# Local layers: value products that load the values and move the turned softmax weights, in four 64 by 64 pieces, with weights divided before they are turned

## The chip, the cores and the metric

One core of one Trainium2 chip. The time is the device time of one execution in microseconds (us), from the runs shown; shorter is better. Engines are named as in the profile: PE (TensorE matmuls), PEld (TensorE weight loads), DVE (VectorE), ACT (ScalarE), POOL (GpSimd), SP (SyncE, which issues DMAs).

## The reference, cut to what matters

The program runs four stages on 2 x 1024 tokens of width 128: a gated delta rule, six local layers, a windowed attention and a mixture of columns. The change touches the local layers alone. Each of the six does local attention with 16 heads of width 64 and windows of 32 tokens (each window attends to itself and the window before), and then a gated feed-forward:

```python
q, k = l2norm(q) * qs, l2norm(k) * ksc          # then rotary tables
sim = einsum('bhwie,bhwje->bhwij', q, k2) * 8.0  # 32 queries by 64 keys a window
attn = softmax(where(mask, -max, sim), -1)
out = einsum('bhwij,bhwje->bhwie', attn, v2)
y = out.reshape(b, n, 1024) @ Wo
h = a * gelu(gate) @ W2 + b2                     # (a, gate) = layernorm(x) @ W1 + b1
```

Everything is fp32, but for the mask, which is bf16.

## The kernel before

The 2048 tokens are 16 tiles of 128; six layers make 96 tiles. `local_layers` is one loop over n, software-pipelined: each of the five engines runs through the same n with its own list of pieces, and semaphores tie them. In iteration n TensorE does, in this order:

- the second projection of q and k of tile n+2 (`project`, L1254; four of 512 columns a tile, spread over the iteration), the masks of tile n, `output(n-2)` (L1364), the scores of tile n (L1288, 64 matmuls of 64 rows by 32 columns),
- `turn_probs(n-1)` (L1305): eight transposes of the exponentials of tile n-1, half 1 first; half 0 waits for h_rdy, which DVE's `add_back(n-2)` gives (L1715, L1716),
- the third projection, then `values(n-1)` (L1332): for each of 8 pairs of heads, 4 windows and 2 heads, the turned weights (64 keys by 32 queries) are loaded and the values (64 keys by 64) are moved, into 32 partitions of bank O[e],
- `turn_qk(n+1)` (L1358) twice, the fourth projection, `project_v(n+1)` (L1266) into both banks O, `turn_qk(n+1)` twice more, the first projection of tile n+3, and last `turn_outputs(n-1)` (L1345): eight transposes of oS through the banks T.

DVE does the four ropes of tile n+2 (L1673, L1679 and a sum L1683 each), `soft_shift(n)` (L1688 maximum, L1692 subtraction), `keep_outputs(n-1)` (L1708: two products of O by the reciprocal sums, into oS), and `sums(n)` (L1697, and L1700 the reciprocal). ACT does the squares (L1522), the exponentials (L1535), the copies of turned weights (L1528), queries and keys (L1557), values (L1566) and, as the last of an iteration, of the turned outputs (`keep_oT`, L1543). POOL adds the two rope parts (L1844), computes inverse roots on 36 columns (L1883 to L1890) and scales (L1853). SP spreads the values of tile n+1 over `vw` with six or eight DMAs (L1206 and on).

Four tiles are a group for the feed-forward, whose pieces fall on iterations by n mod 4: 0 has gates and linears (L1395, L1400) with the gelu on ACT, 1 has `narrow` (L1405) and the turning in of a group, 2 has the moments on DVE (L1722, L1726), 3 has DVE's L1741, ACT's normalising (L1584) and the copy of the turned norm (L1577). Where a matmul is fp32 it stands in the trace as two instructions.

Of the kernel before, what the change touches and what calls it, by code (L numbers as in the profile page):

```python
# [1082 lines left out]
def local_layers(nc, x, h0, og, ident, identb, dram):  # L1083

    with ExitStack() as ctx:
# [23 lines left out]
        oS = sb("l_oS", [P, 2, 512])  # L1109
# [40 lines left out]
        s_done, mx_rdy, sd_rdy, e_rdy, rs_sum, rs_rdy = (sem("l_" + s) for s in (  # L1150
            "s_done", "mx_rdy", "sd_rdy", "e_rdy", "rs_sum", "rs_rdy"))
        v_done, v_rdy, vw_rdy = (sem("l_" + s) for s in ("v_done", "v_rdy", "vw_rdy"))
        pT_done, pT_rdy, pv_done, oS_rdy, oT_done, oT_rdy, y_done, h_rdy = (sem("l_" + s) for s in (
            "pT_done", "pT_rdy", "pv_done", "oS_rdy", "oT_done", "oT_rdy", "y_done", "h_rdy"))
# [83 lines left out]
        def _(pe):  # L1238
# [18 lines left out]
            def project_v(m):  # L1257
                if m == 0:
                    pe.wait_ge(w_ld[0], w_need(0))
                    pe.wait_ge(o_x_rdy, NT)  # L1260
                for e in range(2):
                    if m >= 2:
                        pe.wait_ge(oS_rdy, 2 * (m - 2) + e + 1)
# [44 lines left out]
            def values(m):  # L1308
                p, n = m % 2, m + 1
                pe.wait_ge(pT_rdy, 2 * m + 2)  # L1310
                pe.wait_ge(vw_rdy, VW_TOTAL[m])
                pe.wait_ge(v_rdy, 2 * min(n, TILES - 1) + 2)
                if n == TILES:
                    pe.wait_ge(oS_rdy, 2 * m)
# [9 lines left out]
                for pair in range(HP):  # L1324
                    for wd in range(NWIN):
                        for e in range(2):
                            r = slice(DH * e, DH * e + DH)
                            if (wd, e) == (1, 0) or (wd, e) == (3, 1):
                                keys = vn[p][r, e, DH * pair:DH * pair + DH]
                            else:  # L1330
                                keys = vw[p][r, wd, DH * pair:DH * pair + DH]
                            last = pe.matmul(O[e][WIN * wd:WIN * wd + WIN, DH * pair:DH * pair + DH],  # L1332
                                             pT[r, pair, WIN * wd:WIN * wd + WIN], keys, start=True, stop=True,
                                             skip_group_check=True)
                last.then_inc(pv_done, 1)

            def turn_outputs(m):
                pe.wait_ge(oS_rdy, 2 * m + 2)
                for half in range(2):
                    if m + 2 < TILES:  # L1340
                        pe.wait_ge(qkT_rdy, 4 * (m + 2) + half + 3)
                    else:
                        pe.wait_ge(pT_rdy, 2 * m + 2)
                    for i in range(4):
                        last = pe.transpose(T[half][:, P * i:P * i + P], oS[:, half, P * i:P * i + P], ident[:])  # L1345
                    last.then_inc(oT_done, 1)
# [21 lines left out]
            def bank_free(n, bank):  # L1368
# [3 lines left out]
                else:  # L1372
                    pe.wait_ge(oS_rdy, 2 * min(n, TILES) - 1 + bank)
# [71 lines left out]
            for n in range(FIRST_SLOT, LAST_SLOT + 1):  # L1445
# [66 lines left out]
                if has(n - 1):  # L1512
                    turn_outputs(n - 1)

        @block.scalar
        def _(act):
# [13 lines left out]
            def exps(m):  # L1530
                act.wait_ge(sd_rdy, m + 1)
                if m >= 2:
                    act.wait_ge(pT_done, 2 * (m - 1))
                    act.wait_ge(rs_sum, m - 1)
# [75 lines left out]
            for n in range(FIRST_SLOT, LAST_SLOT + 1):  # L1610
# [45 lines left out]
                if has(n - 1):  # L1656
                    keep_oT(n - 1)

        @block.vector
        def _(dve):  # L1660
# [41 lines left out]
            def keep_outputs(m):  # L1702
                dve.wait_ge(pv_done, m + 1)
                dve.wait_ge(rs_rdy, m + 1)
                if m >= 1:
                    dve.wait_ge(oT_done, 2 * m)
                for e in range(2):
                    dve.tensor_tensor(oS[:, e, :].rearrange("p (a d) -> p a d", d=DH), O[e][:].rearrange("p (a d) -> p a d", d=DH),  # L1708
                                      rs[m % 2][:, HP * e:HP * e + HP].rearrange("p (a o) -> p a o", o=1).to_broadcast([P, HP, DH]),
                                      ALU.mult).then_inc(oS_rdy, 1)  # L1710
# [91 lines left out]
            for n in range(FIRST_SLOT, LAST_SLOT + 1):  # L1802
# [24 lines left out]
                if has(n - 1):  # L1827
# [135 lines left out]
def pack_local_weights(Wqkv, q_scale, k_scale, Wo, ln_g, ln_b, W1, b1, W2, b2):  # L1963
# [4 lines left out]
    Wo = Wo.reshape(DEPTH, HP, 2, DH, D).transpose(0, 2, 1, 3, 4)  # L1968
# [733 lines left out]
```

## Time and profile before

| | |
|---|---|
| median of 3 runs | 2593.45 us (2589.08 to 2597.86) |
| profiled execution | 2587.35 us, of which the span 2585.6 |
| busy share of the span | PE 92%, PEld 61%, DVE 73%, ACT 52%, POOL 61% |
| local layers | about 544 to 2170 us of the span |
| granted TensorE clock, whole span | 0.955 |

A busy share is time in which the engine has an instruction under way. Matmuls overlap in the pipeline: what a run of them costs is the time from its first start to the next run's start, which the timeline shows, and not the sum of durations. Idle time is put down to what ended it; "issue" is time for which no semaphore and no engine is to blame.

### The profile page before, as it was taken

The page shows a single profiled execution, that of the slowest core. Times are in us where ns is not written, and L with a number is a line of the kernel's source. Part 1 is how long each engine was busy: PE and PEld are TensorE (multiplying, and loading weights), DVE is VectorE, ACT ScalarE, POOL GpSimd, SP SyncE. Part 2 cuts the span into 40 slices and gives each one's busy share as a digit, 9 for nine tenths or more (in the row PEclk, how much of TensorE's full clock was granted, in tenths as well). Part 3 has the DMA queues.
Part 4 walks back from the last instruction along what each step waited for, and adds up shares of the span by engine and source line. Part 5 has one row for each costly group of instructions (what it writes and reads, how often), then busy time and mean ns, then how long its engine had stood idle before and what let it go on. Part 6 is the DMA issues. An engine that isn't in the chain of part 4 may idle for free. (4 is left out here: it accounts for less than half of the span.)

```text
span 2585.6 us, 101069 instructions
## 1 busy us (share of the span) xinstructions
PE 2377.5 (92%) x42687; PEld 1582.9 (61%) x42687; DVE 1876.0 (73%) x3768; ACT 1352.8 (52%) x2404; POOL 1572.1 (61%) x2965
## 2 busy tenths in 40 slices
PE   6968999789999999999999999999999996799976
PEld 3226888656666666666666666666666664345544
DVE  5863554488888888888888888888888873676615
ACT  3742332245666665666666566565665653255533
POOL 2115565389777877787778877787777770132320
PEclk8987999899999999999999999999999998789977
DMA  1001111222112131213121222122111110000000
GB/s 39 1 14 26 33 26 33 84 92 54 48 52 68 48 86 48 68 52 85 52 60 52 81 61 52 56 71 70 52 44 45 49 52 14 29 4 4 4 1 17
DMA packets 99519, 117.84 MB, mean 46 GB/s; under 512 B 41326, under 2 KB 57598, under 8 KB 98302
## 3 DMA queue, kind: packets, MB, share of 16 engines
q1 hardware_dynamic: 99070, 111.38, 15.8%
q8 instruction: 339, 5.55, 0.9%
q14 instruction: 110, 0.90, 0.1%
HBM read 29.27 MB, written 7.34 MB: 14 GB/s over the span
## 5 line engine op out<-in xcount | busy, mean ns | idle before, releaser
L1844 POOL TENSOR_TENSOR l_rot_a<-l_rot_a,l_rot_b 128x512 f32<-128x512 f32 x384 | 482.1, 1275 | 215.4 <-DVE l_rot_b L1679 215.3
L1254 PE MATMUL l_A<-l_wts,l_H 128*128 128x512 f32 x768 | 394.8, 596 | 7.4 <-DMA l_wts<-in_l_wts 3.3
L1853 POOL TENSOR_TENSOR l_qk<-l_rot_a,l_rn 128x512 f32<-128x512 f32 x384 | 388.3, 1042 | 20.1 <-POOLq L1891 20.1
L1673 DVE TENSOR_TENSOR l_rot_a<-l_A,l_tab 128x512 f32<-128x512 f32 x384 | 259.2, 675 | 164.0 <-ACT l_sq L1522 153.9
L1528 ACT ACTIVATE l_pT<-l_T 128x512 f32<-128x512 f32 x192 | 106.7, 595 | 427.6 <-PE l_T L1305 427.4
L1522 ACT ACTIVATE l_sq<-l_A 128x512 f32<-128x512 f32 x384 | 229.1, 597 | 105.6 <-PE l_A L1254 103.3
L1679 DVE TENSOR_TENSOR l_rot_b<-l_A,l_tab 128x512 f32<-128x512 f32 x384 | 261.1, 680 | 0.0
L1683 DVE TENSOR_REDUCE l_ss<-l_sq 128x8 f32<-128x512 f32 x384 | 259.7, 676 | 0.0
L1358 PEld LDWEIGHTS l_T<-ident,l_qk 128*128 128x128 f32 x1536 | 172.0, 141 | 71.8 <-issue 55.7
L1358 PE MATMUL l_T<-ident,l_qk 128*128 128x128 f32 x1536 | 206.9, 276 | 8.8 <-POOL l_qk L1853 5.4
L1364 PEld LDWEIGHTS l_T<-l_oT,l_wts 128*128 128x128 f32 x1536 | 186.3, 192 | 31.1 <-issue 22.1
L1266 PE MATMUL l_O<-l_wts,l_H 128*128 128x512 f32 x384 | 184.2, 602 | 6.5 <-DVE l_oS L1708 2.9
L1364 PE MATMUL l_T<-l_oT,l_wts 128*128 128x128 f32 x1536 | 187.2, 275 | 1.0 <-ACT l_oT L1543 1.0
L1332 PEld LDWEIGHTS l_O<-l_vw,l_pT 64*32 64x32 f32 x9216 | 129.3, 105 | 94.9 <-ACT l_pT L1528 73.4
L1332 PE MATMUL l_O<-l_vw,l_pT 64*32 64x64 f32 x9216 | 153.5, 225 | 20.1 <-issue 17.6
L2186 ACT ACTIVATE a_pT<-a_t 128x384 f32<-128x384 f32 (+1 forms) x256 | 104.6, 463 | 107.2 <-PE a_t L2078 101.8
L1688 DVE TENSOR_REDUCE l_mx<-l_S 128x16 f32<-128x1024 f32 x96 | 117.6, 1225 | 57.2 <-PE l_S L1288 56.5
L2218 DVE CUSTOM_DVE_ANT_0 a_junk<-a_s,a_mask 128x384 f32<-128x384 f32 (+1 forms) x256 | 121.8, 521 | 47.3 <-PE a_s L2064 46.3
L1332 PE MATMUL l_O<-l_vn,l_pT 64*32 64x64 f32 x3072 | 152.4, 225 | 2.4 <-issue 2.1
L1288 PE MATMUL l_S<-l_kT,l_qT 64*32 64x64 f32 x12288 | 146.7, 225 | 2.0 <-issue 2.0
L1566 ACT ACTIVATE l_vn<-l_O 128x512 f32<-128x512 f32 x192 | 114.5, 597 | 52.5 <-PE l_O L1266 52.2
L1254 PEld LDWEIGHTS l_A<-l_wts,l_H 128*128 128x128 f32 x768 | 120.2, 192 | 32.5 <-issue 26.7
(375 smaller groups left out, 5143.1 us busy)
## 6 DMA issues: line engine op xcount, KB each, us to landing
l_vw<-l_vn SPq DMA_DIRECT2D x384, 128.0 KB
l_vw<-l_vn SPq DMA_DIRECT2D x360, 64.0 KB
l_wts<-in_l_wts SPq DMA_DIRECT2D x18, 650.0 KB, 4.9
c_lower_out<-c_amt SPq DMA_DIRECT2D x16, 384.0 KB, 2.8
l_tab<-in_l_tables SPq DMA_DIRECT2D x6, 1024.0 KB, 5.3
l_wts<-in_l_wts SPq DMA_DIRECT2D x6, 635.5 KB, 4.5
c_inv<-c_bx SPq DMA_DIRECT2D x96, 8.0 KB
result<-x SPq DMA_DIRECT2D x4, 256.0 KB, 2.3
```

What stands on the lines that cost most here:

```text
L1254: pe.matmul(A[j % 2][:], cols(m), w_of(m)[:, C_QKV + 512 * j:C_QKV + 512 * j + 512], start=True, stop=True).then_inc(pq_done, 1)
L1266: pe.matmul(O[e][:], cols(m), w_of(m)[:, C_V + 512 * e:C_V + 512 * e + 512], start=True, stop=True).then_inc(v_done, 1)
L1288: last = pe.matmul(S[WIN * wd:WIN * wd + WIN, HP * e + pair, :], qT[p][r, pair, WIN * wd:WIN * wd + WIN], kT[r, pair, P * p + WIN * wd:P * ...
L1332: last = pe.matmul(O[e][WIN * wd:WIN * wd + WIN, DH * pair:DH * pair + DH], pT[r, pair, WIN * wd:WIN * wd + WIN], keys, start=True, stop=True,
L1358: last = pe.transpose(T[c % 2][:, P * i:P * i + P], qk[:, c, P * i:P * i + P], ident[:])
L1364: last = pe.matmul(T[0][:, 0:P], w_of(m)[:, C_WO + D * two:C_WO + D * two + D], oT[:, two, :], start=(two == 0), stop=(two == HP - 1))
L1522: act.activation(sq[:, j % 2, :], A[j % 2][:], ACT.Square).then_inc(sq_rdy, 1)
L1673: dve.tensor_tensor(rot_a[p][:, j, :].rearrange("p (a d) -> p a d", d=DH), src.rearrange("p (a d) -> p a d", d=DH), table[:, a, t:t + 1, : ...
L1679: dve.tensor_tensor(rot_b[:, j, :].rearrange("p (a e d) -> p a e d", a=8, e=2), swapped, sins.to_broadcast([P, 8, 2, DH // 2]), ALU.mult). ...
L1683: dve.tensor_reduce(ss[p][:, 8 * j:8 * j + 8], sq[:, j % 2, :].rearrange("p (a d) -> p a d", d=DH), AX, ALU.add).then_inc(ss_rdy, 1)
L1844: pool.tensor_tensor(rot_a[m % 2][:, j, :], rot_a[m % 2][:, j, :], rot_b[:, j, :], ALU.add).then_inc(rot_rdy, 1)
L1853: pool.tensor_tensor(qk[:, j, :].rearrange("p (a d) -> p a d", d=DH), rot_a[p][:, j, :].rearrange("p (a d) -> p a d", d=DH), rn[p][:, 8 * ...
```

## The change

- `values` loads the values (64 keys by 64) and moves the turned weights (32 queries). The output comes out already turned, 64 partitions by 32 columns, in one of four pieces of the array: for even pairs head e on rows and columns 64 e, for odd pairs with the columns swapped, and the bank is that of the pair's parity. The order is half 1, then half 0, each behind its own wait for pT_rdy.
- `turn_outputs`, the buffer oS and DVE's `keep_outputs` are gone. `keep_oT` copies O to oT and stands on ACT between the exponentials and the normalising or `keep_qkT`. The banks O are freed by oT_rdy in place of oS_rdy.
- DVE's new `divide(n)` multiplies the exponentials pn by the reciprocal sums, both in SBUF, behind the last rope of the iteration; `turn_probs` waits for it (pn_rdy) in place of e_rdy.
- `output` waits for a copy of turned keys; the rows of Wo are reordered on the host.

```diff
             def turn_probs(m, half):
                 if half == 1:
-                    pe.wait_ge(e_rdy, m + 1)
-                    if m >= 1:
-                        pe.wait_ge(oT_rdy, 2 * m)
-                    else:
-                        pe.wait_ge(qkT_rdy, 8)
+                    pe.wait_ge(pn_rdy, m + 1)
+                    pe.wait_ge(qkT_rdy, 4 * min(m + 2, TILES))
...
             def values(m):
-                pe.wait_ge(pT_rdy, 2 * m + 2)
...
-                for pair in range(HP):
-                    for wd in range(NWIN):
-                        for e in range(2):
-                            ...
-                            last = pe.matmul(O[e][WIN * wd:WIN * wd + WIN, DH * pair:DH * pair + DH],
-                                             pT[r, pair, WIN * wd:WIN * wd + WIN], keys, start=True, stop=True,
-                                             skip_group_check=True)
+                for half in (1, 0):
+                    pe.wait_ge(pT_rdy, 2 * m + 2 - half)
+                    for two in range(2):
+                        for wd in range(NWIN):
+                            for pair in (4 * half + 2 * two, 4 * half + 2 * two + 1):
+                                bank = pair % 2
+                                for e in range(2):
+                                    r, up = slice(DH * e, DH * e + DH), DH * (e if bank == 0 else 1 - e)
+                                    ...
+                                    at = P * (pair // 2) + WIN * wd
+                                    last = pe.matmul(O[bank][up:up + DH, at:at + WIN], keys, pT[r, pair, WIN * wd:WIN * wd + WIN],
+                                                     start=True, stop=True, skip_group_check=True)
...
-            def turn_outputs(m):
-                pe.wait_ge(oS_rdy, 2 * m + 2)
-                ...
...
             def output(m):
                 pe.wait_ge(oT_rdy, 2 * m + 2)
+                pe.wait_ge(qkT_rdy, min(4 * (m + 2) + 3, 4 * TILES))
...
             def keep_oT(m):
                 if m >= 1:
                     act.wait_ge(y_done, m)
+                act.wait_ge(pv_done, m + 1)
                 for half in range(2):
-                    act.wait_ge(oT_done, 2 * m + half + 1)
-                    act.activation(oT[:, 4 * half:4 * half + 4, :].rearrange("p a q -> p (a q)"), T[half][:], ACT.Copy).then_inc(oT_rdy, 1)
+                    act.activation(oT[:, 4 * half:4 * half + 4, :].rearrange("p a q -> p (a q)"), O[half][:], ACT.Copy).then_inc(oT_rdy, 1)
...
                 if has(n):
                     exps(n)
+                if has(n - 1):
+                    keep_oT(n - 1)
                 if group_at(n, 2) is not None:
                     normed(n, group_at(n, 2))
...
-            def keep_outputs(m):
-                ...
+            def divide(m):
+                pn_of = pn[m % 2][:].rearrange("p a e k -> p e a k")
                 dve.wait_ge(rs_rdy, m + 1)
+                dve.tensor_tensor(pn_of, pn_of, rs[m % 2][:].rearrange("p (e a o) -> p e a o", e=2, o=1).to_broadcast([P, 2, HP, 2 * WIN]),
+                                  ALU.mult).then_inc(pn_rdy, 1)
...
-                if has(n - 1):
-                    keep_outputs(n - 1)
                 if has(n):
                     sums(n)
                 if has(n + 2):
                     rope(n + 2, 3)
+                if has(n):
+                    divide(n)
```

## Rows read from the trace of the kernel before

**Rows 1.** Windows, local layers: us, busy PE, PEld, DVE, ACT, POOL; clock, DMA share, GB/s.

```profile
544.00:2170.00 1626.00, 1570.42 (x31095) 1074.03 (x31095) 1348.29 (x2263) 988.16 (x1677) 1251.01 (x2160) 1.00 0.21 58
```

**Rows 2.** Waits over the whole span: us in total, times, longest.

```profile
POOL l_rot_a L1844 <- DVE l_rot_b L1679: 215.3, 121, 3.4
...
PEld l_O L1266 <- DVE l_oS L1708: 61.1, 132, 1.7
...
PE l_O L1332 <- issue: 19.7, 42, 1.5
...
PE l_T L1358 <- POOL l_qk L1853: 5.4, 10, 1.2
```

**Rows 3.** Timeline, PE around the turned outputs and the products.

```profile
1202.25 1.04 PE L1345 MATMUL l_T<-ident,l_oS 128*128 128x128 f32 x8
1203.12 0.59 PE L1395 MATMUL l_O<-l_xnT,l_wts 128*128 128x512 f32 x1
...
1213.05 0.25 PE L1332 MATMUL l_O<-l_vw,l_pT 64*32 64x64 f32 x2
...
1214.46 0.76 PE L1358 MATMUL l_T<-ident,l_qk 128*128 128x128 f32 x5
```

**Rows 4.** Timeline of loads in other stages, and the clock of the second.

```profile
251.34 0.77 PEld L714 LDWEIGHTS c_left<-c_invT,c_u 64*64 64x64 f32 x12 [0.55 <-issue]
...
L714 PEld LDWEIGHTS c_left<-c_invT,c_u x12: 129/135/135, 251.3 to 252.0; 64*64 64x64 f32 x12
...
2508.80 6.90 PEld L2449 LDWEIGHTS m_gat<-m_gw,m_hT 65*128 65x128 f32 x32
...
2508.80:2515.40 6.60, 6.60 (x32) 6.60 (x32) 0.00 (x0) 0.18 (x1) 4.05 (x15) 0.50 0.01 2
```

**Rows 5.** Groups by line: busy us, mean ns of one, idle before.

```profile
L1708 DVE TENSOR_TENSOR l_oS<-l_O,l_rs 128x512 f32<-128x512 f32 x192 | 122.8, 681 | 5.8 <-PE l_O L1332 5.6
...
L1697 DVE TENSOR_REDUCE l_rs<-l_pn 128x16 f32<-128x1024 f32 x96 | 116.1, 1209 | 0.0
```

**Rows 6.** DVE operations with two SBUF inputs beside POOL; durations min/median/max.

```profile
215.43 0.96 DVE L931 TENSOR_TENSOR c_m<-c_tri,logdecay 128x768 f32<-128x768 f32 x1 [1.17 <-PE c_gps L646]
...
215.43 1.05 POOL L986 TENSOR_TENSOR c_bt<-c_bm,c_bx 48x28 f32<-48x28 f32 x1
...
L986 POOL TENSOR_TENSOR c_bt<-c_bm,c_bx x240: 207/259/1091, 181.5 to 455.4; 48x15 f32<-48x15 f32 x16, 48x39 f32<-48x39 f32 x16, 48x55 f32<-48x55 f32 x16, 48x63 f32<-48x63 f32 x16
...
L1741 DVE SCALAR_TENSOR_TENSOR l_shift<-l_mv,l_rn x24: 152/350/1040, 653.3 to 2177.1; 128x4 f32<-128x4 f32 x24
```

**Rows 7.** Timeline from iteration 1 to 2: DVE's ropes, POOL's addition, PE's turned weights.

```profile
1237.58 0.63 DVE L1673 TENSOR_TENSOR l_rot_a<-l_A,l_tab 128x512 f32<-128x512 f32 x1
1238.12 0.68 DVE L1679 TENSOR_TENSOR l_rot_b<-l_A,l_tab 128x512 f32<-128x512 f32 x1
1238.72 0.68 DVE L1683 TENSOR_REDUCE l_ss<-l_sq 128x8 f32<-128x512 f32 x1
1240.53 0.69 DVE L1673 TENSOR_TENSOR l_rot_a<-l_A,l_tab 128x512 f32<-128x512 f32 x1 [1.13 <-ACT l_sq L1522]
...
1238.88 1.27 POOL L1844 TENSOR_TENSOR l_rot_a<-l_rot_a,l_rot_b 128x512 f32<-128x512 f32 x1 [3.07 <-DVE l_rot_b L1679]
...
1245.65 0.66 PE L1305 MATMUL l_T<-ident,l_pn 128*128 128x128 f32 x4
1246.46 0.66 PE L1305 MATMUL l_T<-ident,l_pn 128*128 128x128 f32 x4 [0.15 <-DVE l_H L1716]
```

**Rows 8.** Timeline of an iteration 3, PE behind the products, and ACT.

```profile
1195.71 1.09 PE L1358 MATMUL l_T<-ident,l_qk 128*128 128x128 f32 x8
...
1196.00 1.64 ACT L1584 ACTIVATE l_xn<-l_xt,l_shift,l_rn 128x128 f32<-128x128 f32 x4
...
1199.50 0.60 ACT L1566 ACTIVATE l_vn<-l_O 128x512 f32<-128x512 f32 x1 [0.43 <-PE l_O L1266]
...
1201.73 0.79 ACT L1577 ACTIVATE l_xnT<-l_O,l_wts 128x512 f32<-128x512 f32 x1
```

More of the change, by code:

```diff
@@ L1108, in local_layers @@
         pT = sb("l_pT", [P, HP, P])
-        oS = sb("l_oS", [P, 2, 512])
         oT = sb("l_oT", [P, HP, P])
@@ L1149, in local_layers @@
             "rn_step", "rn_rdy", "qk_rdy", "qkT_done", "qkT_rdy", "kc_rdy"))
-        s_done, mx_rdy, sd_rdy, e_rdy, rs_sum, rs_rdy = (sem("l_" + s) for s in (
-            "s_done", "mx_rdy", "sd_rdy", "e_rdy", "rs_sum", "rs_rdy"))
+        s_done, mx_rdy, sd_rdy, e_rdy, rs_sum, rs_rdy, pn_rdy = (sem("l_" + s) for s in (
+            "s_done", "mx_rdy", "sd_rdy", "e_rdy", "rs_sum", "rs_rdy", "pn_rdy"))
         v_done, v_rdy, vw_rdy = (sem("l_" + s) for s in ("v_done", "v_rdy", "vw_rdy"))
-        pT_done, pT_rdy, pv_done, oS_rdy, oT_done, oT_rdy, y_done, h_rdy = (sem("l_" + s) for s in (
-            "pT_done", "pT_rdy", "pv_done", "oS_rdy", "oT_done", "oT_rdy", "y_done", "h_rdy"))
+        pT_done, pT_rdy, pv_done, oT_rdy, y_done, h_rdy = (sem("l_" + s) for s in (
+            "pT_done", "pT_rdy", "pv_done", "oT_rdy", "y_done", "h_rdy"))
         x_done, x_rdy, st_rdy, mv_rdy, var_rdy, xn_rdy, xnT_done, xnT_rdy = (sem("l_" + s) for s in (
@@ L1262, in project_v @@
                     if m >= 2:
-                        pe.wait_ge(oS_rdy, 2 * (m - 2) + e + 1)
+                        pe.wait_ge(oT_rdy, 2 * (m - 2) + e + 1)
                     elif m == 1:
@@ L1313, in values @@
                 if n == TILES:
-                    pe.wait_ge(oS_rdy, 2 * m)
+                    pe.wait_ge(oT_rdy, 2 * m)
                 if group_at(n, 1) is not None:
@@ L1323, in values @@
                     pe.wait_ge(back_rdy, group_at(n, 5) - (GROUPS - 4) + 1)
-                for pair in range(HP):
-                    for wd in range(NWIN):
-                        for e in range(2):
[L1327 to L1331, printed above, removed]
-                            last = pe.matmul(O[e][WIN * wd:WIN * wd + WIN, DH * pair:DH * pair + DH],
-                                             pT[r, pair, WIN * wd:WIN * wd + WIN], keys, start=True, stop=True,
-                                             skip_group_check=True)
@@ L1335, in values @@
-                last.then_inc(pv_done, 1)
-            def turn_outputs(m):
-                pe.wait_ge(oS_rdy, 2 * m + 2)
[L1339 to L1346, printed above, removed]
+                for half in (1, 0):
[6 more added lines that the diff above has]
+                                    r, up = slice(DH * e, DH * e + DH), DH * (e if bank == 0 else 1 - e)
+                                    if (wd, e) == (1, 0) or (wd, e) == (3, 1):
+                                        keys = vn[p][r, e, DH * pair:DH * pair + DH]
+                                    else:
+                                        keys = vw[p][r, wd, DH * pair:DH * pair + DH]
+                                    at = P * (pair // 2) + WIN * wd
+                                    last = pe.matmul(O[bank][up:up + DH, at:at + WIN], keys, pT[r, pair, WIN * wd:WIN * wd + WIN],
+                                                     start=True, stop=True, skip_group_check=True)
@@ L1372, in bank_free @@
                 else:
-                    pe.wait_ge(oS_rdy, 2 * min(n, TILES) - 1 + bank)
+                    pe.wait_ge(oT_rdy, 2 * min(n, TILES) - 1 + bank)
             def group_in(n, k):
@@ L1511, in _ @@
                     project_delta(1)
-                if has(n - 1):
-                    turn_outputs(n - 1)
         @block.scalar
@@ L1533, in exps @@
                     act.wait_ge(pT_done, 2 * (m - 1))
-                    act.wait_ge(rs_sum, m - 1)
                 act.activation(pn[m % 2][:].rearrange("p a e k -> p e a k"), sd[:].rearrange("p (e a) k -> p e a k", e=2),
@@ L1655, in _ @@
                     keep_delta(3)
-                if has(n - 1):
-                    keep_oT(n - 1)
         @block.vector
@@ L1826, in _ @@
                         add_delta(t)
-                if has(n - 1):
-                    keep_outputs(n - 1)
                 if has(n):
@@ L1967, in pack_local_weights @@
     wts[:, :, C_V:C_WO] = Wqkv[:, :, 2 * INNER:].reshape(DEPTH, P, HP, 2, DH).transpose(0, 1, 3, 2, 4).reshape(DEPTH, P, INNER)
-    Wo = Wo.reshape(DEPTH, HP, 2, DH, D).transpose(0, 2, 1, 3, 4)
+    Wo = Wo.reshape(DEPTH, HP, 2, DH, D)
+    Wo = np.concatenate([Wo[:, 0::2], Wo[:, 1::2, ::-1]], 1)
     wts[:, :, C_WO:C_W1] = Wo.reshape(DEPTH, HP, P, D).transpose(0, 2, 1, 3).reshape(DEPTH, P, HP * D)
```

7 lines of the change are left out of this document (removed).

## Prediction

> **What bounds the kernel now.** I read the table by windows first. In the local layers (544 to 2170 us, 96 tiles, 16.9 us each) TensorE is busy 97% of the time, VectorE 83%, GpSimd 77%, ScalarE 61%, and the granted clock is 1.00, the 2.4 GHz level [rows 1]. So TensorE sets the pace. Next the waits: GpSimd waits 215 us for VectorE, which is slack; TensorE's loads wait 61 us for the VectorE copies of the value products, and its matmuls stand 19.7 us inside those products with no semaphore to blame ("issue") [rows 2]. Last the timeline of one group of four tiles (four loop iterations, some 68 us; I call them iteration 0 to 3 by n mod 4), because the feed-forward pieces make the iterations unequal and a wait can only be seen at its place.
>
> **The change on TensorE.** Removed: eight transposes a tile. They start at 1202.25 and their successor at 1203.12: 0.87 us a tile [rows 3].
> The 64 value products remain 128 load and matmul pairs (fp32 takes two), but a pair now loads 64 columns and moves 32, on 4 pieces of the array instead of 8. Before, 128 pairs take 1213.05 to 1214.46, 1.41 us, 11.0 ns a pair [rows 3]. The new shape is not in the trace. Lower bound: nothing slower than now, 1.41 us. Price by load: 128-column loads with 16 moved columns run 32 in 6.90 us (less one load's 0.33: 212 ns each) at a clock of 0.50 [rows 4], so 106 ns at 1.00 and 53 ns for 64 columns; four pieces loading at once give 13.3 ns a pair, 1.70 us. The other near row, 64 by 64 weights with 64 moved columns on one piece, gives (0.77 - 0.135) / 11 = 58 ns a pair [rows 4], 14.4 ns over four pieces, 1.85 us. With 0.1 for the entry from the full array, an estimate, I take the second: 1.95 us, +0.54. Upper bound: load and move one after the other on a piece, (53 + 27) / 4 = 20 ns, 2.6 to 2.7 us. Of the 0.2 us a tile of "issue" inside these products (19.7 / 96 [rows 2]) I expect half to hide behind the slower stream: +0.44 net.
> Today 128 pairs on two groups of rows run at 11.0 ns a pair [rows 3], so pieces in one group of rows do work at the same time. The Trainium skill says otherwise: by its page "TensorE: Matmul & The Clock Gate" (Part 3, the mechanism) a load overlaps matmuls in flight only if they are in another row group. By that rule a pair of 27 + 53 ns on two groups would be 40 ns, the products 5.1 us a tile before and after; this case's trace disagrees with it, by 1.41 us.
> If TensorE alone counted: (-0.87 + 0.44) x 96 = -41 us.
>
> **VectorE and GpSimd.** Removed: two copies of 681 ns [rows 5], 1.36 us. Added: one multiply of 128x1024, both inputs in SBUF. By the sum over the same array, 1209 ns [rows 5], the multiply is 1.2 us: about even. But it meets GpSimd. At 215.43 a VectorE multiply with both inputs in SBUF (0.96 us) and a small GpSimd operation start together, and the latter takes 1.05 us instead of its median 0.26 [rows 6]: it stands until VectorE is done. The reverse shows at L1741: four elements, both inputs in SBUF, take 0.15 to 1.04 us, median 0.35 [rows 6]; the long ones are those that find GpSimd in an operation. The multiply stands right behind the last rope; GpSimd's 1.27 us addition starts 0.08 us after that rope's second product (1238.80 to 1238.88) and the multiply is ready 0.6 us after it [rows 7], so it waits some 0.7 us, then holds GpSimd's inverse roots for 1.2. Price: VectorE +0.7 a tile, GpSimd +1.1. Bounds: 0 and 0 if they never meet; 1.27 and 1.2 if always at the worst point. GpSimd has 2.2 us of waiting a tile (215 / 96 [rows 2]), so I cost its share at nothing on the path; where TensorE already waits for GpSimd's turned keys (5.4 us in 10 places [rows 2]) it is uncovered, up to 1.1 us a group.
>
> **ScalarE and the order.** It keeps two copies of 0.5 us start to start, now from O, between exponentials and the turned queries; before they closed the iteration. Bank O is now freed by ScalarE. In most iterations that is no later than the VectorE copies were. SP's queue is unchanged: it spreads the values right after ScalarE's copies of them, which come some 0.4 us later, and they are used two iterations on: hidden. The turning of weights now waits for the multiply, but from the last rope's end at 1239.40 to that turn at 1245.65 lie 6.2 us in a short iteration [rows 7], against 1.9: hidden.
>
> **Where the saving goes**, iteration by iteration, shifts against before:
> 1 to 2: VectorE's first rope began at 1240.53 after waiting for ScalarE's square [rows 7]. That square follows a projection that comes 0.4 to 0.5 later. And the last rope, from 1237.58, moves only to 1237.0 (the copies are gone, but ScalarE's two copies delay its square), the sum of squares ends at 1238.85, GpSimd's addition at 1239.6, the multiply at 1240.85. So the first rope is 0.3 late, and with it moments, second rope and L1716, for which TensorE already waited at 1246.46 [rows 7]. In place of -0.43: +0.3.
> 2 to 3: from there +0.44 - 0.87, but the next multiply again pushes the two ropes, and L1716, which was not late before, ends 1 us behind the scores. TensorE goes on at +0.3.
> 3 to 0: ScalarE is full. The normalising at 1196.00 followed the exponentials; now it follows the products' end (their successor started at 1195.71; +0.7 by the shift and the slower products) and two copies (some 1.0): 1197.5. Everything down to the turned norm (L1577, 1201.73 to 1202.52) moves by 0.9, net of the gap of 0.43 and one of 0.18 that close [rows 8]. The gates, at 1203.12 [rows 3], had 0.6 us of slack, just what the turned outputs gave them: +0.35.
> 0 to 1: the slower products hide behind the table load and the exponentials; -0.87, less 0.4 for banks that ScalarE frees late, less 0.2 for the product behind the multiply: -0.1 on the sum so far.
> A group: about +0.25 us; 24 groups: +6 us. Against the profiled execution (2587.35, span 2585.6 and 1.75 around it) that is 2593.4; that execution lies 6.1 us under the median of 2593.45, on which I put the forecast: 2593.45 + 6.5 = 2600 us.
>
> **The rivals.**
> Saved time passes (faster). ScalarE and VectorE catch up because issue stalls leave the products altogether and gaps absorb the rest: of the 41 us some 33 arrive, 2560 us. For it: TensorE 97% busy against 83% [rows 1]. Against: the wait at 1246.46 and the full ScalarE of iteration 3. It decides from the point at which the rope chain is under 0.3 us late. Chance 0.27.
> Load and move don't overlap: 20 ns a pair, 2.65 us, +0.8 a tile more, nearly all on the path: +72, 2665 us. For it: no row with the load longer than the move on several pieces. Against: at 11.0 ns with 8 pieces a piece has 88 ns for 27 + 53, so even now it isn't excluded. Chance 0.08.
> One piece at a time in a group of rows, for loads of 53 ns: 27 ns a pair, 3.4 us, +1.5 a tile more, +150 us, 2750. Against: today's 11.0 ns. Chance 0.02. [...]
> The lock reaches TensorE: each group pays another 1.1 us for late keys: +26, 2622 us (2600 + 22, some slack left). Chance 0.10.
> Nothing moves: the moved work is hidden everywhere and the 0.43 is lost in the same waits: 2593. Chance 0.08.
> My forecast, balance slightly on the slow side, 2585 to 2615: chance 0.45.
>
> **Numbers.** What can be told from no change is 0.3%, 7.8 us. Forecast's case: 0.20 within, 0.25 above. First rival: 0.25 faster, 0.02 within. Nothing moves: 0.07 within, 0.01 faster. The rest slower. Faster 0.26, same 0.29, slower 0.45. Range 2555 to 2645: it takes in the faster rival with a margin, the late keys and half of the non-overlap case, and leaves out under 0.2.
>
> **What would show it.** Products from first start to the next line's start 1.9 to 2.0 us, loads of 64x64 some 135 ns; above 2.4 the overlap is refuted. No L1345, no L1708. The multiply 1.2 us where GpSimd is idle and up to 1.9 where not; the GpSimd operation behind it over 1 us longer than its kind. VectorE's busy time up by some 0.3 to 0.7 a tile, the first rope of an iteration released by VectorE itself instead of ScalarE. TensorE's waits for L1716 grow from iteration 1 to 3, and the gates wait for L1577. TensorE's share of the local layers falls to about 95%. The prediction is wrong if TensorE stays at 97% with the span shorter, or if the products take over 2.4 us.

## The result, and the profile after

The changed kernel takes 2613.38 us, median of 4 runs (2610.99 to 2619.11), the kernel before 2593.3 in the same comparison (4 runs): ratio 1.0091, 95% interval 1.0073 to 1.0108. The forecast was 2600. It is slower by 20 us. Profiled execution: 2613.39, span 2611.7, which is 26.1 more than the span before; 22.8 of them lie between the first masks and the last output of the local layers. The medians and ratios below leave out six executions of E3, E5, E6 and E9 that took 2783.67 to 7657.47 us.

The table by windows over the local layers, with the columns of [rows 1]:

```profile
544.00:2195.00 1651.00, 1556.98 (x30336) 1062.93 (x30335) 1408.69 (x2167) 980.26 (x1680) 1337.37 (x2165) 1.00 0.21 57
```

TensorE is busy 94% of a longer time (97% before), at the same granted clock. VectorE has 60 us more to do, 0.63 a tile, GpSimd 86, 0.90 a tile. Groups by line, with the columns of [rows 5], for what is new:

```profile
L1332 PEld LDWEIGHTS l_O<-l_pT,l_vw 64*64 64x64 f32 x9216 | 192.1, 135 | 89.0 <-issue 69.4
L1332 PE MATMUL l_O<-l_pT,l_vw 64*64 64x32 f32 x9216 | 205.8, 220 | 15.2 <-issue 14.3
L1691 DVE TENSOR_TENSOR l_pn<-l_pn,l_rs 128x1024 f32<-128x1024 f32 x96 | 178.1, 1855 | 0.1
L1826 POOL TENSOR_TENSOR l_rot_a<-l_rot_a,l_rot_b 128x512 f32<-128x512 f32 x384 | 495.7, 1314 | 153.4 <-DVE l_rot_b L1665 153.4
L1865 POOL TENSOR_SCALAR l_ss<-l_ss 128x36 f32<-128x36 f32 x96 | 100.6, 1048 | 8.1
```

The multiply (L1691) takes 1.86 us in the mean, though 1.22 at best. GpSimd's first inverse root (L1865, before L1883 with 0.34 us) takes 1.05. The waits of TensorE's two queues (us in total, times, longest):

```profile
PE l_T L1301 <- DVE l_H L1698: 26.3, 24, 1.6
...
PE l_O L1384 <- ACT l_xnT L1563: 13.2, 24, 0.9
...
PEld l_O L1332 <- issue: 77.6, 95, 1.8
...
PEld l_T L1301 <- DVE l_H L1698: 35.4, 36, 1.8
...
PEld l_O L1384 <- ACT l_xnT L1563: 32.2, 24, 1.4
```

Two waits grew: the turning of weights that waits for VectorE's sum into H, and the gates that wait for ScalarE's turned norm (before, 0.6 us of slack). The loads of the products only seem to wait longer for "issue" (28.2 us before): most of it is another label for the same idle time. These are the other labels at that line, before and after:

```profile
PEld l_O L1332 <- ACT l_pT L1528: 73.4, 96, 1.0
...
PEld l_O L1332 <- DMA l_vw<-l_vn: 19.3, 26, 0.8
```

Together the loads stand 101.6 us there before and 96.9 after, and the matmuls 19.7 us and 22.4 for "issue".

To put a size on each I read off the timeline where each run of matmuls starts, and took the time to the next run's start, as mean over 20 groups of four tiles (tiles 8 to 87). Us a group, with three of the experiments beside it:

| | before | after | no multiply | old products, no multiply | moments later |
|---|---|---|---|---|---|
| turned outputs, 4 | 3.48 | 0 | 0 | 0 | 0 |
| products, 4 | 7.06 | 9.20 | 9.32 | 7.81 | 9.44 |
| turned weights, iteration 2 (H) | 1.61 | 2.30 | 2.30 | 2.25 | 1.01 |
| turned weights, iteration 3 (H) | 0.93 | 1.14 | 0.93 | 0.93 | 1.45 |
| second turned keys, iteration 3 (before the turned norm) | 0.87 | 1.30 | 1.32 | 1.32 | 1.30 |
| projection ahead of the gates, with the wait for L1563 | 0.86 | 1.54 | 1.55 | 1.54 | 1.55 |
| all else | 53.16 | 53.22 | 53.10 | 53.88 | 53.62 |
| group | 67.97 | 68.70 | 68.52 | 67.73 | 68.37 |

So 3.48 us are saved a group, 2.14 go to the products, 0.90 to two waits for H, 1.11 to ScalarE's normalising chain, and 0.06 to all else: +0.73, or 14.7 us in the 20 groups. "All else" holds two shifts that nearly cancel: the scores take 0.38 longer (5.88 to 6.26), the projection of values and the one ahead of it 0.58 less. The groups of a kernel differ among themselves; the standard error of their mean is 0.10 us before and 0.27 after, so two kernels whose group times differ by a few tenths aren't told apart by these times alone.

The first eight tiles, where the pipeline fills, carry another 5.9 us: from the first masks to those of tile 8 it is 120.3 us before and 126.2 after. There TensorE waits for GpSimd's keys; all of this row falls into those tiles:

```profile
PE l_T L1346 <- POOL l_qk L1835: 6.8, 12, 1.5
```

Before, the row is 5.4 us in 10 places [rows 2], 4.3 of them in the first eight tiles.

The wait for H, in the timeline from iteration 1 to 2 (the same tiles as [rows 7]), TensorE, VectorE and GpSimd:

```profile
1255.47 1.88 PE L1253 MATMUL l_A<-l_wts,l_H 128*128 128x512 f32 x4
1257.19 0.59 PE L1273 MATMUL l_S<-l_maskb,identb 128*128 128x512 bf16 x2
...
1261.21 0.66 PE L1301 MATMUL l_T<-ident,l_pn 128*128 128x128 f32 x4
1263.16 0.65 PE L1301 MATMUL l_T<-ident,l_pn 128*128 128x128 f32 x4 [1.29 <-DVE l_H L1698]
...
1255.21 1.93 DVE L1691 TENSOR_TENSOR l_pn<-l_pn,l_rs 128x1024 f32<-128x1024 f32 x1
1257.17 0.69 DVE L1659 TENSOR_TENSOR l_rot_a<-l_A,l_tab 128x512 f32<-128x512 f32 x1
...
1259.26 0.87 DVE L1704 BATCH_NORM_STATS2 l_st<-l_xt 128x6 f32<-128x128 f32 x4
...
1262.81 0.29 DVE L1698 TENSOR_TENSOR l_H<-l_T,l_H 64x128 f32<-64x128 f32 x1
...
1254.78 1.28 POOL L1826 TENSOR_TENSOR l_rot_a<-l_rot_a,l_rot_b 128x512 f32<-128x512 f32 x1 [3.71 <-DVE l_rot_b L1665]
1256.14 1.20 POOL L1865 TENSOR_SCALAR l_ss<-l_ss 128x36 f32<-128x36 f32 x1
```

Two projections start at 1255.47, and the next thing is the mask: the turned outputs no longer stand between them. Of the two, the first (1255.47) feeds the square, the first rope (1257.17), the moments, the second rope and the sum into H (end 1263.10): 7.6 us, while the turning of weights begins at 1261.21. The multiply, 1.93 us long instead of 1.22, starts during GpSimd's addition (1254.78 to 1256.06) and ends at 1257.14, 1.08 behind it; GpSimd's next operation, ready at 1256.14, ends only at 1257.34.

The gates, in an iteration 3 (the one of [rows 8]): ScalarE's queue, then TensorE.

```profile
1210.44 1.06 ACT L1521 ACTIVATE l_pn<-l_sd 128x1024 f32<-128x1024 f32 x1 [0.34 <-DVE l_sd L1678]
1211.59 1.09 ACT L1529 ACTIVATE l_oT<-l_O 128x512 f32<-128x512 f32 x2
1212.56 1.64 ACT L1570 ACTIVATE l_xn<-l_xt,l_shift,l_rn 128x128 f32<-128x128 f32 x4
...
1217.89 0.80 ACT L1563 ACTIVATE l_xnT<-l_O,l_wts 128x512 f32<-128x512 f32 x1
...
1217.12 0.60 PE L1378 MATMUL l_O<-ident,l_xn 128*128 128x128 f32 x4
1217.56 1.02 PE L1253 MATMUL l_A<-l_wts,l_H 128*128 128x512 f32 x2
1218.74 1.98 PE L1384 MATMUL l_O<-l_xnT,l_wts 128*128 128x512 f32 x4 [0.16 <-ACT l_xnT L1563]
```

Two copies of outputs stand ahead of the normalising, which starts 5.42 us behind the scores' end in place of 3.53 (means of 20 groups). The copy of the turned norm ends at 11.15 in place of 9.94, and the gates follow it at 11.21. Before they started at 10.54, 0.6 behind it.

### The profile page after: what moved, and what is told of

Same layout as the page of the kernel before. It is cut to its first block and busy times, and to the rows that moved or that the text cites. A ratio compares the mean times of both kernels' runs of the same rounds, so it can differ in the third digit from the quotient of the medians.

```text
span 2611.7 us, 99341 instructions
## 1 busy us (share of the span) xinstructions
PE 2363.0 (90%) x41919; PEld 1569.4 (60%) x41919; DVE 1934.1 (74%) x3672; ACT 1343.9 (51%) x2404; POOL 1658.9 (64%) x2965
## 5 line engine op out<-in xcount | busy, mean ns | idle before, releaser
L1826 POOL TENSOR_TENSOR l_rot_a<-l_rot_a,l_rot_b 128x512 f32<-128x512 f32 x384 | 495.7, 1314 | 153.4 <-DVE l_rot_b L1665 153.4
L1253 PE MATMUL l_A<-l_wts,l_H 128*128 128x512 f32 x768 | 384.2, 597 | 4.8 <-DMA l_wts<-in_l_wts 3.3
L1332 PEld LDWEIGHTS l_O<-l_pT,l_vw 64*64 64x64 f32 x9216 | 192.1, 135 | 89.0 <-issue 69.4
L1332 PE MATMUL l_O<-l_pT,l_vw 64*64 64x32 f32 x9216 | 205.8, 220 | 15.2 <-issue 14.3
L1332 PE MATMUL l_O<-l_pT,l_vn 64*64 64x32 f32 x3072 | 191.7, 219 | 8.0 <-issue 8.0
L1691 DVE TENSOR_TENSOR l_pn<-l_pn,l_rs 128x1024 f32<-128x1024 f32 x96 | 178.1, 1855 | 0.1
L1332 PEld LDWEIGHTS l_O<-l_pT,l_vn 64*64 64x64 f32 x3072 | 163.9, 135 | 8.3 <-issue 8.2
L1253 PEld LDWEIGHTS l_A<-l_wts,l_H 128*128 128x128 f32 x768 | 125.6, 192 | 63.9 <-issue 58.1
```

The source lines that it names most:

```text
L1253: pe.matmul(A[j % 2][:], cols(m), w_of(m)[:, C_QKV + 512 * j:C_QKV + 512 * j + 512], start=True, stop=True).then_inc(pq_done, 1)
L1332: last = pe.matmul(O[bank][up:up + DH, at:at + WIN], keys, pT[r, pair, WIN * wd:WIN * wd + WIN], start=True, stop=True, skip_group_check=True)
L1691: dve.tensor_tensor(pn_of, pn_of, rs[m % 2][:].rearrange("p (e a o) -> p e a o", e=2, o=1).to_broadcast([P, 2, HP, 2 * WIN]), ALU.mult).th ...
L1826: pool.tensor_tensor(rot_a[m % 2][:, j, :], rot_a[m % 2][:, j, :], rot_b[:, j, :], ALU.add).then_inc(rot_rdy, 1)
```

## The experiments

Each kernel was timed in 5 rounds beside the kernel before. All but E10 start from the changed kernel.

**E1. Normalising first, then the copies of outputs (ScalarE).**

```diff
                     exps(n)
-                if has(n - 1):
-                    keep_oT(n - 1)
                 if group_at(n, 2) is not None:
                     normed(n, group_at(n, 2))
+                if has(n - 1):
+                    keep_oT(n - 1)
```

> The changed kernel with one swap on ScalarE: the two copies of the outputs (keep_oT) stand behind the normalising of the group, not ahead of it. Only iterations of kind 3 (n mod 4 = 3) change. Theory (the gain is given back at three places, one of them the gates waiting for the turned norm, L1577): TensorE's loads no longer wait some 1.3 us 24 times for that copy; the slot from iteration 3 to 0 falls from 19.56 to about 18.9 us, in all 24 x 0.7 = 15 us, so about 2598 (ratio to before 1.002). Rival (the slower products alone make the time): the copies are off the path and the time stays at 2613.

Measured 2603.01 us, ratio 1.0061 (1.0043 to 1.0078), by the ratios 8 us less than the changed kernel, where 15 were expected. The normalising starts at 3.99 behind the scores, the second turned keys of iteration 3 are back at 0.87; the projection ahead of the gates still takes 1.37. ScalarE's order is a third of the loss.

**E2. The multiply ahead of the last rope (VectorE).**

```diff
                     sums(n)
-                if has(n + 2):
-                    rope(n + 2, 3)
                 if has(n):
                     divide(n)
+                if has(n + 2):
+                    rope(n + 2, 3)
```

> The changed kernel with divide(n) ahead of the last rope of the iteration, right behind the reciprocal, in the gap in which VectorE waited for a square and GpSimd for the rope. Theory (the multiply and GpSimd shut each other out, and it pushes the first rope of the next iteration): the multiply takes 1.24 us instead of 1.85 on average, the last rope starts no more than 0.4 us later, the first rope 1 us earlier; TensorE's waits for L1698 fall back from 35 to about 15 us; 10 to 15 us shorter than the changed kernel, about 2601 (ratio 1.003). Rival (slower products alone): no difference, 2613. If the gap is not there, the rope is pushed by 1.25 us, GpSimd's chain with it, and it is slower than 2613.

Measured 2614.32, ratio 1.0098 (1.0076 to 1.012): nothing, although the multiply falls to 1.44 us in the mean, the first inverse root to 0.34 and the turning in iteration 3 to 0.93. The turning in iteration 2 still takes 2.26. **E3** is E1 and E2 together:

> Both edits. Theory: they lie at different iterations, so their gains add: 2598 + 2601 - 2613, about 2586 (ratio 0.997). If they were one and the same wait, 2598.

Measured 2596.43, ratio 1.0033 (1.0021 to 1.0044). Behind E1's order the early multiply is worth 0.3%, by itself nothing. The starts in iteration 3, in us behind the end of the scores (means of 20 groups), show why:

| | before | after | E1 | E2 | E3 |
|---|---|---|---|---|---|
| exponentials | 2.57 | 3.06 | 3.03 | 2.68 | 2.69 |
| normalising | 3.53 | 5.42 | 3.99 | 5.24 | 3.65 |
| gates | 10.54 | 11.21 | 10.77 | 11.12 | 10.53 |

The early multiply brings the exponentials forward by 0.4. With the copies of outputs ahead, the normalising doesn't follow them; only behind E1's order does it, and the gates are back where they were. In tiles 8 to 87 E3 takes 67.97 us a group, as the kernel before; of what is left, 5.8 us lie in the first eight tiles (126.1 us against 120.3).

**E4. The products of before in their old order, all else as changed.**

```diff
-                    for two in range(2):
+                    for pair in range(4 * half, 4 * half + 4):
...
-                                    last = pe.matmul(O[bank][up:up + DH, at:at + WIN], keys, pT[r, pair, WIN * wd:WIN * wd + WIN],
-                                                     start=True, stop=True, skip_group_check=True)
+                                    last = pe.matmul(O[e][WIN * wd:WIN * wd + WIN, DH * pair:DH * pair + DH],
+                                                     pT[r, pair, WIN * wd:WIN * wd + WIN], keys, start=True, stop=True,
+                                                     skip_group_check=True)
```

> The changed kernel with the products in their old shape and order (turned weights loaded, 64x32, values moved, 64 columns, eight pieces) within the new structure: the output is not turned then, so what follows computes with wrong numbers; the time of the products alone is taken back, 2.00 to 1.41 us a tile. The slower-products theory: -0.59 on the path in every one of 96 tiles, -57 us, 2556 (ratio 0.986). My theory: less, since half of it is hidden behind ScalarE and VectorE chains: in iterations 1 and 3 most of it counts (the outputs' copies follow the products), in 0 it is hidden behind the exponentials: about -30 to -40 us, 2578 (ratio 0.994).

Measured 2595.67, ratio 1.0031 (1.0016 to 1.0045). At their fastest the old products save 0.59 us a tile, 57 us; 16 arrive (1.0091 to 1.0031). TensorE's waits for GpSimd's keys grow to 13.3 us, from 6.8.

**E5. No multiply.**

```diff
-                    pe.wait_ge(pn_rdy, m + 1)
+                    pe.wait_ge(rs_rdy, m + 1)
...
-                dve.tensor_tensor(pn_of, pn_of, rs[m % 2][:].rearrange("p (e a o) -> p e a o", e=2, o=1).to_broadcast([P, 2, HP, 2 * WIN]),
-                                  ALU.mult).then_inc(pn_rdy, 1)
+                pass
```

> The changed kernel without the multiply of the exponentials by the reciprocal sums (the turning waits for the reciprocals instead; the outputs stay undivided). VectorE loses 1.85 us a tile. Theory A (the multiply pushes the rope chain, and with it the sum into H for which TensorE's turning waits): those waits (62 us over both TensorE queues) fall back to the 26 us of before, some 0.5 to 1.0 us a group of four tiles, so a ratio to the kernel before of 0.999 to 1.004. Theory B (the multiply is hidden but for the lock on GpSimd; ScalarE's order and the slower products make the loss): 1.006 to 1.009, as with the multiply moved forward.

Measured 2601.51, ratio 1.0034 (1.0021 to 1.0048). The number is that of theory A, the mechanism is not. TensorE still waits for H in iteration 2, here in the waits and the timeline (the same tiles again):

```profile
PE l_T L1301 <- DVE l_H L1695: 25.6, 23, 1.5
```

```profile
1251.51 1.88 PE L1253 MATMUL l_A<-l_wts,l_H 128*128 128x512 f32 x4
...
1259.13 0.66 PE L1301 MATMUL l_T<-ident,l_pn 128*128 128x128 f32 x4 [1.38 <-DVE l_H L1695]
...
1253.20 0.69 DVE L1659 TENSOR_TENSOR l_rot_a<-l_A,l_tab 128x512 f32<-128x512 f32 x1 [1.87 <-ACT l_sq L1509]
...
1258.78 0.30 DVE L1695 TENSOR_TENSOR l_H<-l_T,l_H 64x128 f32<-64x128 f32 x1
```

VectorE stands idle for 1.87 us and the first rope starts 1.69 us behind the projection; the sum into H ends 7.57 behind it. Over 20 groups the mean from that projection's start to H is 7.45 us before, 7.48 after, 7.43 here and 7.43 in E6. In these four kernels the chain has one length, whatever VectorE does ahead of it. So theory A falls for iteration 2 (it holds for iteration 3, 1.14 to 0.93), and a third theory, C, takes its place: the turned outputs were the cover of this chain, and their removal lays it open. Most of what E5 gains lies in the first eight tiles: 118.4 us there in place of 126.2, and only 3.6 us in the 20 groups.

**E6. Old products and no multiply: of the change only the saving and ScalarE's order are left** (the edits of E4 and E5).

> The changed kernel with the value products of before in shape and count (64 keys by 32 queries loaded, 64 columns moved) and no multiply: of the change only its saving (no turned outputs, 0.87 us a tile) and ScalarE's new order are left; the outputs are neither divided nor turned. If the saving arrives whole: 83 us less than before, ratio 0.968. Theory A: all but ScalarE's late normalising (about 0.9 us a group) arrives, 60 us, 0.977. Theory B (other waits of the same chains stand right behind the ones removed): at most half of it, 0.985 to 0.995.

Measured 2583.26, ratio 0.9961 (0.9945 to 0.9977). Both added costs are gone, and of 83 us (0.87 x 96) only 10 arrive. The table says where the 3.48 us a group go: 0.64 to H, 1.13 to ScalarE's chain, 0.75 to the products themselves, though their code is the old one, and 0.72 to the rest. For the products, TensorE's waits at their line in E6, and in E4:

```profile
PE l_O L1330 <- issue: 38.5, 44, 2.3
...
PEld l_O L1330 <- issue: 100.0, 125, 2.4
```

```profile
PE l_O L1330 <- issue: 31.7, 35, 2.3
...
PEld l_O L1330 <- issue: 90.5, 112, 2.4
```

The first pair is E6, the second E4. Before, PE stood there 19.7 us for "issue" [rows 2], 18.8 less than in E6, and PEld, with all its labels, 101.6 against 120.0. The same 256 short instructions (128 loads, 128 matmuls) take 1.81 us a tile in the mean before and 2.05 in E6, with the same fastest run of 1.41.

The DMA records in the kept traces show what the long ones of these stalls are. One DMA queue brings instructions in transfers of 16384 bytes, one for every 250 of TensorE's loads and matmuls. In tiles 8 to 87 of all 14 kernels there are 233 "issue" stalls of over 0.4 us in front of a matmul of the products, and every one of them ends 1.20 to 1.67 us behind the end of such a transfer. At a random moment that holds in 8 of 100 cases, and of TensorE's matmuls that waited as long for a semaphore it holds for 22 of 402. So these are waits for instructions. In tiles 8 to 87 they sum to 11.2 us before, 16.6 after, 21.6 in E4 and 26.7 in E6: that is the 15 us by which the products grew from before to E6.

**E7. Old products, E1's and E2's orders together.**

> The products of before, ScalarE's copies behind the normalising, and the multiply ahead of the last rope, all together in the changed kernel (outputs not turned). By itself the first measured 1.0031 and the other two together 1.0033, against 1.0091 for the changed kernel. If the costs add up on one path: 1.0091 - 0.0060 - 0.0058 = 0.997. If each only uncovers the next wait: 1.001 to 1.003. If the saved turned outputs come through once both are gone: 0.985.

Measured 2589.20, ratio 0.9995 (0.9982 to 1.0008): between adding up (0.997) and giving back (1.001). The "issue" time at the products is the largest of all, 40.9 and 109.8 us in the two queues.

**E8. A second sum in place of the multiply.**

```diff
-                dve.tensor_tensor(pn_of, pn_of, rs[m % 2][:].rearrange("p (e a o) -> p e a o", e=2, o=1).to_broadcast([P, 2, HP, 2 * WIN]),
-                                  ALU.mult).then_inc(pn_rdy, 1)
+                dve.tensor_reduce(rs_again[:].rearrange("p (e a) -> p e a", e=2), pn[m % 2][:].rearrange("p a e k -> p e a k"), AX,
+                                  ALU.add).then_inc(pn_rdy, 1)
```

> The multiply (two inputs in SBUF, 1.24 us where nothing disturbs it, 1.86 in the mean) is replaced by a second sum over the same array (one input, 1.21 us), in the same place with the same semaphores; outputs undivided. Theory L (the meeting with GpSimd costs time on the path): the instruction falls from 1.86 to 1.22 us, GpSimd's additions from 1314 to 1275 ns, and the ratio from 1.009 to 1.004 or less. Theory T (only VectorE's time at that place matters, or nothing of it): 1.007 to 1.010.

Measured 2606.84, ratio 1.0049 (1.0036 to 1.0063). The edit also adds the buffer `rs_again`. Groups by line:

```profile
L1826 POOL TENSOR_TENSOR l_rot_a<-l_rot_a,l_rot_b 128x512 f32<-128x512 f32 x384 | 482.3, 1275 | 228.0 <-DVE l_rot_b L1666 228.0
...
L1691 DVE TENSOR_REDUCE l_rs_again<-l_pn 128x16 f32<-128x1024 f32 x96 | 116.1, 1209 | 0.1
```

With one input the instruction takes 1.21 us at the same place, and GpSimd's additions are back at 1275 ns. Theory L holds: of the multiply's price (1.0091 to 1.0034, some 15 us) the meeting with GpSimd is 1.0091 to 1.0049, some 11 us, within 6 either way; the remaining 4 (E8 against E5) aren't clear of noise. The traces say where it lies: the first eight tiles take 120.1 us in place of 126.2, the 20 groups together only 2 us less. TensorE's matmuls wait half as long for GpSimd's keys:

```profile
PE l_T L1347 <- POOL l_qk L1835: 3.4, 6, 1.2
```

**E9. The moments behind the third rope**, to test C by itself: 1.5 us of VectorE leave the chain to H.

```diff
                     edge_back(group_at(n, 1))
-                    moments(n, group_at(n, 1))
...
                     rope(n + 2, 2)
+                if group_at(n, 1) is not None:
+                    moments(n, group_at(n, 1))
```

> The changed kernel with one edit: the moments of the normalising (eight short VectorE instructions, 1.5 us) stand behind the third rope of their iteration instead of ahead of the second, so behind the sum into H for which TensorE's turning waits. Theory C (from the first projection of a tile to that sum lies a chain of fixed length, 7.5 us in both kernels; the turned outputs stood beside it, and their removal only uncovers it): the turning of iteration 2 takes 0.93 us in place of 2.30, 1.3 us a group of four tiles or 32 us in all, less what other waits give back: ratio 0.997 to 1.001 against 1.0091. Rival A (the multiply pushes the ropes): already spoken against by the run without the multiply, where that turning still took 2.30; by it the VectorE work only comes elsewhere, 1.006 to 1.009.

Measured 2605.25, ratio 1.0072 (1.0049 to 1.0095). The chain is 6.03 us long and the turning in iteration 2 takes 1.01 in place of 2.30: C is shown at its place. Who waits for H, in us and times (in the changed kernel 35.4 and 26.3):

```profile
  PEld l_T L1301: 13.9, 21
  PE l_T L1301: 8.9, 14
```

But of 1.29 us a group only 0.33 arrive, and 5 us in all, which is not clear of noise (the changed kernel's interval is 1.0073 to 1.0108): iteration 3 turns 0.31 later, the products take 0.24 more, all else 0.40.

**E10. The same edit in the kernel before.**

> The same edit to the kernel before. There the turning of iteration 2 takes 1.61 us, so 0.68 us a group is to be had, 16 us: ratio 0.994 by theory C. Then the change is a loss of 0.9% on the kernel as it was and one of 0.3 to 0.6% with this edit on both. By rival A nothing: 0.998 to 1.001.

Measured 2609.88, ratio 1.0085 (1.0061 to 1.0109): slower, against both theories. The turning falls to 0.93 as C says, but now the moments stand ahead of `keep_outputs`, and the projection of values waits for that bank. The waits, and the timeline of an iteration 2:

```profile
PE l_O L1266 <- DVE l_oS L1708: 26.5, 24, 2.1
```

```profile
1255.45 0.59 PE L1254 MATMUL l_A<-l_wts,l_H 128*128 128x512 f32 x1
1257.02 1.98 PE L1266 MATMUL l_O<-l_wts,l_H 128*128 128x512 f32 x4 [0.97 <-DVE l_oS L1708]
```

The projection ahead of it takes 2.18 us to its successor in place of 1.00. The change takes just this wait away (ScalarE frees the bank), so with the moments later on both sides it is even: 1.0072 against 1.0085, intervals that overlap.

**E11. E3, the moments later, and the masks of iteration 0 ahead of the gates.**

```diff
+                if group_at(n, 3) is not None and has(n):
+                    masks(n)
                 if group_at(n, 3) is not None:
                     k = group_at(n, 3)
                     pe.wait_ge(xnT_rdy, k + 1)
...
-                if has(n):
+                if group_at(n, 3) is None and has(n):
                     masks(n)
```

> The changed kernel with all that the runs point to: ScalarE's copies behind the normalising, the multiply ahead of the last rope, the moments behind the third rope, and the masks of iteration 0 (0.43 us of TensorE) ahead of the gates, where they cover part of the wait for the copy of the turned norm. Theory C: 1.0033 for the first two, less 1.3 us a group for the moments and 0.4 for the masks, 41 us: 0.987 to 0.990, faster than both kernels and than the kernel before with the moments later. If the next wait takes half of it: 0.995.

Measured 2593.71, ratio 1.0017 (1.0002 to 1.0031). The projection and the masks ahead of the gates take 0.86 and 0.49: that wait is covered. A new one stands in iteration 2, where the last rope, now behind moments and multiply, frees its bank late:

```profile
PE l_A L1253 <- DVE l_rot_b L1667: 25.1, 19, 2.3
```

**E12. E11 with the multiply of iteration 2 back behind the last rope.**

```diff
-                if has(n):
+                if has(n) and group_at(n, 1) is None:
                     divide(n)
                 if has(n + 2):
                     rope(n + 2, 3)
+                if has(n) and group_at(n, 1) is not None:
+                    divide(n)
```

> The last kernel with one edit: in iteration 2, which has the moments, the multiply goes back behind the last rope. There the last projection of the iteration took 3.07 us to its successor in place of 1.72, because the last rope (behind moments, sum and multiply) frees its bank late. Theory C (each wait is read at its place and only the next one in the same chain takes over): 1.35 us a group come back, of which about 0.5 is lost again where iteration 3 turns weights, since the multiply then pushes the first rope and the sum into H; 0.8 us a group, 20 us, ratio 0.994 against 1.0017, 2574 us, faster than the kernel before. Rival (VectorE itself is full from iteration 2 into 3, so whatever the order the same work ends at the same time): 1.000 to 1.002.

Measured 2594.19, ratio 1.0020 (1.0007 to 1.0033): the rival's number. The wait for the last rope goes (4.5 us left on PE), iteration 2 is 1.12 us shorter and iteration 3 0.74 longer, by the wait for H that E11 didn't have:

```profile
PE l_T L1301 <- DVE l_H L1700: 12.6, 16, 1.1
...
PEld l_T L1301 <- DVE l_H L1700: 18.3, 24, 1.3
```

No version with the whole computation beats the kernel before; E11 and E12 come within 0.2%. In tiles 8 to 87 E3, E11 and E12 take 67.97, 68.08 and 67.88 us a group, no more than their scatter from the 67.97 before. There the costs that were added eat the saving up whole.

## Why the prediction was right, and where it was not

**The sign and the frame held.** TensorE's own account favours the change (-1.34 us a group by the table, forecast -1.72), and waits of other engines take more than that back. The time lies in the forecast's case, at the upper end of its 2585 to 2615, but that owes something to luck: the forecast was 6.5 us slower and it is 20. The sum was short, +0.25 us a group against +0.73, and had no term for the first eight tiles, another 5.9 us.

**The products.** Forecast 1.95 us, measured 2.00 at the fastest, loads of 135 ns; both rivals on them (2.65 and 3.4 us) are refuted. The first was also mispriced: 2.65 is 0.7 above 1.95, not 0.8, and +72 on 2600 isn't 2665. By the Trainium skill ("TensorE: Matmul & The Clock Gate", Part 3, The mechanism) a load overlaps matmuls in flight only when its row group is another. By that rule the pair of 27 + 53 ns would take 40 ns on two row groups, an estimate; the 128 pairs take 2.00 us, 15.6 ns a pair, so the trace disagrees, as it did with the old shape (11.0 ns). (The 27 ns is a move of 32 columns, which the prediction doesn't work out: two instructions of 512 columns take 0.86 us, so 32 columns 27 ns.) The step that failed is that half of the "issue" time, 0.1 us a tile, would hide behind the slower stream. Half of that does: the fastest run rises by 0.59, the mean by 0.54 (2.14 / 4), not 0.44, 10 us in all.

**Iteration 1 to 2.** The place was right, and the size +0.53 behind the turning (-0.16 + 0.69) against +0.3. The reason was wrong, so that the sign is right here was luck. I had the multiply make the first rope late; it starts 1.70 us behind its projection before and 1.71 after. E5 without the multiply shows the same 2.30. The chain from the projection is fixed, and the 0.87 us of turned outputs ran beside it. **Iteration 2 to 3:** here the multiply does push H, as forecast (it ends 0.51 behind the scores, before 0.61 ahead; I had said 1).

**Iteration 3 to 0** is where the rest lies. The forecast's running sum was +0.35 at the gates and is +0.63 there; the gates' own run takes 0.10 more and the scores of iteration 0 another 0.10, for which the forecast had nothing. From iteration 3's scores the gates are 0.67 later. The slack of 0.6 was read rightly. The copy of the turned norm ends 1.21 later than before in place of 0.9. The exponentials are 0.5 late too (3.06 for 2.57), but in E2 and E5, where they come 0.3 to 0.4 earlier, the gates move by 0.1 at most: the copies of outputs stand ahead of the normalising and wait for the products (in E2 in 18 of 20 groups, the products' end being 0.4 behind that of the exponentials). E1 shows that ScalarE's order is behind some 8 us of it, and E3 that the late exponentials count once the copies are out of the way. **Iteration 0 to 1:** forecast -0.1, measured -0.08.

**The lock.** The multiply's 1.2 and 1.9 us are as forecast, as are GpSimd's +0.90 a tile (1.1) and VectorE's +0.63 (0.3 to 0.7). But I priced it at nothing on the path beyond the iterations named, and E8 puts it at 11 us, the larger part in the first eight tiles. There the rival of the late keys came true, at a few us and not at 1.1 in every group. Whether VectorE's 0.7 us of standing or GpSimd's 0.86 is the dearer isn't told apart: E2 removes the second and part of the first, without a gain.

**Nothing was hidden twice.** Single removals don't add up: E4 returns 16 of 57 us, E6 10 of 83, E9 5 of 31. The growth of "issue" at the products once long instructions vanish around them (E4, E6, E7) is a wait for instructions, as the transfers in E6 show. That the eight long transposes gave the supply time to catch up fits, but no run changed the supply alone. The scores of iteration 2 take 0.20 longer, all scores 0.38 a group. Some of it is "issue" as well (on PE 1.2 us before and 4.7 after, in tiles 8 to 87); the rest stays open.

## What to carry to other kernels

Before taking work off the busiest engine, look at what runs beside that work: a chain on other engines that starts ahead of it and ends just behind it becomes a wait of the same length. Read each wait at its place and name the one that stands next; in a pipeline that is full on three engines, only fractions of a removed cost arrive, here between a tenth and a third in E4, E6 and E9, and a loss in E10. Look at the tiles in which the pipeline fills apart from the rest: their waits are others. Copies that an engine takes over should be placed behind the longest chain of that engine, not where the old wait happened to be.

## What the runs showed of the hardware

A VectorE multiply of 128x1024 with both inputs in SBUF and GpSimd's operations held each other up: 1.22 us at the fastest, 1.92 in the median (right behind GpSimd's addition), and the GpSimd operation behind it 1.20 in place of 0.34; with one input (E8, 1.21) neither happens. The kernel before shows it by itself: of its 24 small operations at L1741 (both inputs in SBUF, 0.15 us at the fastest) 19 end 16 to 20 ns behind a GpSimd operation that was running when they started, the longest after 1.04 us. In fp32, at a granted clock of 1.00, 128 pairs of a 64-row, 64-column load and a matmul of 32 columns over four pieces take 2.00 us at the fastest, 15.6 ns a pair; with 32-column loads and 64 moved columns over eight pieces 1.41, 11.0 ns. And the same 256 instructions take between 1.41 and over 3 us, without a semaphore to blame: their stalls of over 0.4 us all end 1.20 to 1.67 us behind the end of a 16384-byte transfer of instructions.
